# An attention block of 32 heads: new orders in the engine queues, and one subtraction moved from VectorE to GpSimd

**Profiler page.** How to read it: one execution, slowest core, us unless ns; L and a number is a source line. 1 busy time by engine, 2 the same in 40 slices (tenths; PEclk the granted TensorE clock), 3 DMA queues, 4 the chain that set the end, 5 groups by cost and what they waited for, 6 DMA issues and landing times.

```text
span 1174.8 us, 16608 instructions
## 1 busy us (share of the span) xinstructions
PE 1059.3 (90%) x5480; PEld 875.7 (75%) x5480; DVE 782.9 (67%) x1842; ACT 633.2 (54%) x1306; POOL 513.5 (44%) x506
## 2 busy tenths in 40 slices
PE   6999889998999889998999989998999989994898
PEld 3678778786878778786878768786878768784776
DVE  4668765686558765587548766587548856584576
ACT  6446753575346753476337754476337654473443
POOL 2525642465225642356225543356325643353234
PEclk8999999999999999999999999999999999997999
DMA  6352301222102401223102311123102311123001
GB/s 216 119 179 95 104 19 54 63 73 81 54 1 73 120 24 55 63 64 90 54 1 69 111 38 54 50 77 90 55 1 63 104 49 55 46 80 99 1 19 55
DMA packets 61118, 79.84 MB, mean 68 GB/s; under 512 B 5669, under 2 KB 46757, under 8 KB 60905
## 3 DMA queue, kind: packets, MB, share of 16 engines
q1 hardware_dynamic: 61032, 78.77, 21.9%
HBM read 55.69 MB, written 23.07 MB: 67 GB/s over the span
## 4 chain that ended last, share of the span: by engine, by line
PE 67%; ACT 12%; DVE 11%; issue 5%; POOL 2%; DMA 2%; SPq 1%; POOLq 0%; DVEq 0%; ACTq 0%
PE accumulators L629 18%; PE accumulators L659 15%; PE accumulators L644 15%; PE scores L589 9%; PE transposed L602 6%; ACT qr L927 2%; ACT qr L926 2%; DVE p_large L1169 2%; ACT p_large L892 2%; DVE pb_lo L1181 2%; ACT pb_hi L900 2%; PE scores L857 2%; DVE turned L1193 2%; POOL qc L1540 1%; ACT o_hi L917 1%
## 5 line engine op out<-in xcount | busy, mean ns | idle before, releaser
L1527 POOL TENSOR_SCALAR p_large<-p_large,rowinv 128x640 f32<-128x640 f32 (+3 forms) x128 | 125.8, 983 | 243.5 <-DVE rowinv L1174 243.5
L1181 DVE TENSOR_TENSOR pb_lo<-transposed,pb_hi 128x512 fp32r<-128x512 f32 (+3 forms) x256 | 138.7, 583 | 104.5 <-ACT pb_hi L900 104.5
L1536 POOL TENSOR_TENSOR qr<-qr,trig 128x512 f32<-128x512 f32 x80 | 103.4, 1293 | 229.9 <-ACT qr L927 229.9
L892 ACT ACTIVATE p_large<-p_large,negmax 128x640 f32<-128x640 f32 (+3 forms) x128 | 126.5, 988 | 140.0 <-DVE negmax L1169 140.0
L900 ACT ACTIVATE pb_hi<-transposed 128x512 fp32r<-128x512 f32 (+3 forms) x256 | 117.5, 510 | 145.5 <-PE transposed L602 143.8
L602 PE MATMUL transposed<-ident,p_large 128*128 128x128 f32 x832 | 114.3, 276 | 36.3 <-DVE pb_lo L1181 29.6
L589 PE MATMUL scores<-k_hi,q_hi 128*128 128x512 f32 (+2 forms) x384 | 140.6, 366 | 0.0
L602 PEld LDWEIGHTS transposed<-ident,p_large 128*128 128x128 f32 x832 | 95.5, 141 | 60.2 <-issue 39.3
L1540 POOL TENSOR_TENSOR qc<-qc,qr 128x512 f32<-128x512 f32 x80 | 108.6, 1358 | 63.3 <-DVE qc L1223 60.7
L1169 DVE CUSTOM_DVE_ANT_0 p_large<-scores,mask 128x640 f32<-128x640 f32 (+3 forms) x128 | 128.2, 1010 | 5.8 <-PE scores L589 4.5
L589 PE MATMUL scores<-k_hi,q_lo 128*128 128x512 f32 (+2 forms) x384 | 132.0, 344 | 0.0
(11 more groups left out here) (167 smaller groups left out, 2278.2 us busy)
## 6 DMA issues: line engine op xcount, KB each, us to landing
p_rows<-turned SPq DMA_DIRECT2D x32, 640.0 KB, 2.9
pa_lo<-p_rows SPq DMA_DIRECT2D x128, 160.0 KB, 3.2
stage<-in_L_attn_wq_dram SPq DMA_DIRECT2D x32, 256.0 KB, 2.8
stage<-in_L_attn_wo_dram SPq DMA_DIRECT2D x32, 256.0 KB, 3.5
y<-in_L_wmod_dram SPq DMA_DIRECT2D x4, 512.0 KB, 5.7
stage<-in_L_attn_wk_dram SPq DMA_DIRECT2D x8, 256.0 KB, 2.8
stage<-in_L_attn_wv_dram SPq DMA_DIRECT2D x8, 256.0 KB, 3.8
y<-in_L_wmod_dram SPq DMA_DIRECT2D x1, 2048.0 KB, 10.6
```

The lines of the kernel that those rows point to most:

```text
L892: nc.scalar.activation(row(i), row(i), ACT.Exp, bias=negmax[:, i:i + 1], scale=-1.0, accum_out=rowsum[:, i:i + 1]).then_inc(s_exp, 1)
L1181: nc.vector.tensor_tensor(pt_of(i, part, False), src, f32(pt_of(i, part, True)), ALU.subtract).then_inc(t_lo, 1)
L1527: nc.gpsimd.tensor_scalar(row(i), row(i), rowinv[:, i:i + 1], 1.0, ALU.mult, ALU.mult).then_inc(s_norm, 1)
L1536: nc.gpsimd.tensor_tensor(qr[:, s, :], qr[:, s, :], trig[:, 1, half * HALF:(half + 1) * HALF], ALU.mult).then_inc(r_sin, 1)
```

**Timings so far.**

| | before |
|---|---|
| time, median of 3 runs | 1176.93 us (1176.62 to 1178.44) |
| profiled execution, its own time | 1176.61 us |
| its span | 1174.8 us |
| TensorE busy | 1059.3 us (90%) |
| VectorE busy | 782.9 us (67%) |
| ScalarE busy | 633.2 us (54%) |
| GpSimd busy | 513.5 us (44%) |
| TensorE in the chain that ended last | 67% |

**Reference program.**

```python
h = _layernorm(x) * (1 + ca) + sa
q, k, v = rope(h @ wq), rope(h @ wk), h @ wv          # 32, 8 and 8 heads of 128
scores = einsum('bhtd,bhsd->bhts', q, repeat(k, 4)) / sqrt(128)
att = softmax(where(causal_mask, scores, -inf))
x = x + ga * ((att @ repeat(v, 4)) @ wo)
h = _layernorm(x) * (1 + cb) + sb
x = x + gb * (h @ W.T + b + lora_of_the_chosen_rank(h))
```

**Patch.** Four things are reordered, and one moves. The copies of tile 4's transposes come ahead of the swap copies and weight splits. The last projection's bank is emptied at the start of the next `front`, ahead of masks 0 and 1, and mask 4 comes ahead of the last turn. The weights are loaded and split in another order around a group's end (q, wo 3, k, v in place of wo 3, q, k, v), v's split coming earlier in `back`. The FFN weight's load is issued ahead of the last column turn. The low part of the early weights (`early_lo`) is taken by GpSimd, between normalising tiles 6 and 7. The tail's queues follow the same orders (left out below, but for GpSimd's).

```diff
@@ -429,18 +429,20 @@
         W_FIRST = [("k", 0), ("q", 0), ("v", 0)]
-        W_GROUP = [("q", 1), ("q", 2), ("wo", 0), ("q", 3), ("wo", 1), ("wo", 2), ("wo", 3)]
-        W_NEXT = [("q", 0), ("k", 0), ("v", 0)]
-        W_PER = len(W_GROUP) + len(W_NEXT)
+        W_GROUP = [("q", 1), ("q", 2), ("wo", 0), ("q", 3), ("wo", 1), ("wo", 2)]
+        W_LATE = [("q", 0), ("wo", 3), ("k", 0), ("v", 0)]
+        W_PER = len(W_GROUP) + len(W_LATE)
         def w_number(what, at, ahead=0):
             if what in W_GROUP:
                 base = len(W_FIRST) + W_GROUP.index(what) + 1 + W_PER * (at.g + ahead)
+            elif what == ("wo", 3):
+                base = len(W_FIRST) + len(W_GROUP) + (2 if at.g + ahead < GROUPS - 1 else 1) + W_PER * (at.g + ahead)
             elif at.g + ahead == 0:
                 base = W_FIRST.index(what) + 1
             else:
-                base = len(W_FIRST) + len(W_GROUP) + W_NEXT.index(what) + 1 + W_PER * (at.g + ahead - 1)
+                base = len(W_FIRST) + len(W_GROUP) + W_LATE.index(what) + 1 + W_PER * (at.g + ahead - 1)
             return base if at.turn is None else base + at.turn * W_PER
         def w_slot(what, at, ahead=0):
@@ -550,16 +552,18 @@
                 load(("wo", 1), at)
                 load(("wo", 2), at)
                 turn_columns(R * g + 2)
-                load(("wo", 3), at)
                 if g + 1 < GROUPS:
                     load(("q", 0), at, 1)
+                    load(("wo", 3), at)
                     load(("k", 0), at, 1)
+                else:
+                    load(("wo", 3), at)
+                    sp.wait_ge(r_sum, N.value("r", ("q", (3, 1)), G7))
+                    sp.wait_ge(a_taken, N.value("a", ("q", (3, 1)), G7))
+                    sp.dma_start(fw_in, ffn_w.rearrange("(o p) i -> p o i", p=P)).then_inc(f_in, 16)
                 turn_columns(R * g + 3)
-            sp.wait_ge(r_sum, N.value("r", ("q", (3, 1)), G7))
-            sp.wait_ge(a_taken, N.value("a", ("q", (3, 1)), G7))
-            sp.dma_start(fw_in, ffn_w.rearrange("(o p) i -> p o i", p=P)).then_inc(f_in, 16)
             sp.wait_ge(w_lo, w_number(("wo", 3), G7))
             sp.dma_start(stage[0:MAX_R, 0, :], ffn_a).then_inc(f_low_in, 16)
             sp.dma_start(stage[MAX_R:AG, 0, :], gate_w).then_inc(f_low_in, 16)
@@ -977,8 +981,8 @@
                     rotated_hi(("k", 1), at)
                 if h < R - 1:
                     split_hi(("q", h + 1), at)
-                else:
-                    split_hi(("wo", 3), at)
+                elif at.g + 1 < GROUPS:
+                    split_hi(("q", 0), at, 1)
                 if h or not at.first:
                     output_hi(hb, 1, at, ahead)
                 if h == 0:
@@ -987,29 +991,27 @@
             def back(h, at):
                 last = h == R - 1
-                if last:
-                    split_hi(("q", 0), at, 1)
                 exp(h, 4, at)
                 exp(h, 5, at)
+                transposed_hi(h, 4, at)
+                fill(h, 4, at)
                 if h == 1:
                     split_hi(("wo", 0), at)
                 if h == 2:
                     split_hi(("wo", 1), at)
-                fill(h, 4, at)
-                transposed_hi(h, 4, at)
                 if last:
+                    split_hi(("wo", 3), at)
                     split_hi(("k", 0), at, 1)
                 exp(h, 6, at)
                 transposed_hi(h, 5, at)
                 rotated_hi(("q", ((h + 1) % R, 0)), at, int(last))
+                if last:
+                    split_hi(("v", 0), at, 1)
                 early_hi(h, at)
                 if h == 2:
                     split_hi(("wo", 2), at)
                 exp(h, 7, at)
-                fill(h, 5, at, slice(0, 1) if last else slice(0, -1))
-                if last:
-                    split_hi(("v", 0), at, 1)
-                    fill(h, 5, at, slice(1, -1))
+                fill(h, 5, at, slice(0, -1))
                 if last:
                     rotated_hi(("k", 0), at, 1)
                 transposed_hi(h, 6, at)
...
@@ -1302,10 +1299,11 @@
             def front(h, at):
                 hb, ahead = before(h, at)
+                if h or not at.first:
+                    fill(hb, 5, at, slice(-1, None), -ahead)
                 masked(h, 0, at)
                 masked(h, 1, at)
                 if h or not at.first:
-                    fill(hb, 5, at, slice(-1, None), -ahead)
                     output_lo(hb, 0, at, ahead)
                 fill(h, 1, at)
                 masked(h, 2, at)
@@ -1321,48 +1319,45 @@
                     rotated_lo(("k", 1), at)
                 if h < R - 1:
                     split_lo(("q", h + 1), at)
-                else:
-                    split_lo(("wo", 3), at)
+                elif at.g + 1 < GROUPS:
+                    split_lo(("q", 0), at, 1)
                 turn(h, at, 0, 1, 2)
                 if h or not at.first:
                     output_lo(hb, 1, at, ahead)
                 if h == 0:
                     value_lo(0, at)
                     value_lo(1, at)
+                masked(h, 4, at)
                 turn(h, at, 3)
             def back(h, at):
                 last = h == R - 1
-                masked(h, 4, at)
                 fill(h, 2, at)
-                if last:
-                    split_lo(("q", 0), at, 1)
                 masked(h, 5, at)
                 inverse(h, 4, at)
                 fill(h, 3, at)
                 inverse(h, 5, at)
+                fill(h, 4, at, slice(0, -1))
+                transposed_lo(h, 4, at)
+                masked(h, 6, at)
+                fill(h, 4, at, slice(-1, None))
                 if h == 1:
                     split_lo(("wo", 0), at)
                 if h == 2:
                     split_lo(("wo", 1), at)
-                fill(h, 4, at, slice(0, -1))
-                transposed_lo(h, 4, at)
-                masked(h, 6, at)
-                fill(h, 4, at, slice(-1, None))
                 if last:
+                    split_lo(("wo", 3), at)
                     split_lo(("k", 0), at, 1)
                 inverse(h, 6, at)
                 masked(h, 7, at)
                 transposed_lo(h, 5, at)
                 rotated_lo(("q", ((h + 1) % R, 0)), at, int(last))
-                early_lo(h, at)
+                if last:
+                    split_lo(("v", 0), at, 1)
                 inverse(h, 7, at)
                 if h == 2:
                     split_lo(("wo", 2), at)
-                fill(h, 5, at, slice(0, 1) if last else slice(0, -1))
-                if last:
-                    split_lo(("v", 0), at, 1)
-                    fill(h, 5, at, slice(1, -1))
+                fill(h, 5, at, slice(0, -1))
                 if last:
                     rotated_lo(("k", 0), at, 1)
                 transposed_lo(h, 6, at)
...
@@ -1539,6 +1533,12 @@
                 need(pool, a_taken, N.value("a", name, at, ahead))
                 nc.gpsimd.tensor_tensor(qc[:, s, :], qc[:, s, :], qr[:, s, :], ALU.add).then_inc(r_sum, 1)
+            def early_lo(h, at):
+                n = head_number(h, at)
+                pool.wait_ge(pa_hi_done, n + 1)
+                nc.gpsimd.tensor_tensor(pa_blocks(pa_lo), f32(pa_blocks(pa_lo)), f32(pa_blocks(pa_hi)),
+                                        ALU.subtract).then_inc(pa_lo_done, 1)
+
             def scale_wo(r, at):
                 s = w_slot(("wo", r), at)
@@ -1550,8 +1550,6 @@
                     rotate(("q", (h, 1)), at)
                 if h == 0 and not at.first:
                     rotate(("k", 1), at)
-                if h == R - 1:
-                    scale_wo(3, at)
                 normalise(h, 0, at)
                 normalise(h, 1, at)
                 normalise(h, 2, at)
@@ -1565,8 +1563,11 @@
                 normalise(h, 5, at)
                 if h == 2:
                     scale_wo(2, at)
+                if last:
+                    scale_wo(3, at)
                 rotate(("q", ((h + 1) % R, 0)), at, int(last))
                 normalise(h, 6, at)
+                early_lo(h, at)
                 normalise(h, 7, at)
                 if last:
                     rotate(("k", 0), at, 1)
@@ -1609,8 +1610,12 @@
                     front(h, at)
                     back(h, at)
                 front(R - 1, at)
-            for i in range(4, 8):
-                normalise(3, i, G7)
+            normalise(3, 4, G7)
+            scale_wo(3, G7)
+            normalise(3, 5, G7)
+            normalise(3, 6, G7)
+            early_lo(3, G7)
+            normalise(3, 7, G7)
             root_and_shift(0, f_var, f_stat)
             root_and_shift(1, f_var, f_stat)
```

More of the change, by code:

```diff
@@ L1075, in _ @@
             exp(3, 4, G7)
+            exp(3, 5, G7)
+            split_hi(("wo", 3), G7)
             weight_hi(("W", 0), fw_hi[:, 0, :])
-            exp(3, 5, G7)
             weight_hi(("W", 1), fw_hi[:, 1, :])
@@ L1193, in turn @@
```

(7 more changed lines are left out.)

**Predicted.** TensorE bounds the kernel, busy 1059.3 of 1174.8 us, the rest mostly short waits on late copies. 1176.9 - 70 + 24 + 8 = 1139 us, put at 1138 for VectorE's lighter work; range 1121 to 1160 us.

**Effect.** The edit saved 2.9% of the run time.

The changed kernel takes 1143.27 us (median of 4 runs, 1141.36 to 1144.79), against 1177.6 us for the kernel before on the same chip. The ratio is 0.9708, with a 95% interval of 0.969 to 0.9726: it is faster by 34 us. The profiled execution has a span of 1140.9 us.

What follows compares the result with a forecast made beforehand.

Steps and rivals of the forecast that it cites:

- 70 us of waits taken away: TensorE's waits for tile 4, the next wq, the last projection's bank and the FFN weight go or shrink, together 70 us.
- 24 us for the remainder on GpSimd: Heads 1 and 2 of each group: early weights' remainder ready 1.5 us too late for TensorE, 16 x 1.5 = 24 us.
- 8 us for the crowded splits of head 3: Head 3: splits of wo 3 and k come together, value weight waits for wo 3's slot; 8 us added.
- The move costs TensorE's time: GpSimd needs about 3.2 us for the early remainder's 1280 columns; TensorE waits 1.5 us in heads 1 and 2, 24 us.
- VectorE's lighter load, 1 us: VectorE loses 32 x 1.48 = 47 us of work, which may take a little more away: 1138 instead of 1139 us.
- The bank's copy ahead of the masks, 18.5 us: Last projection's bank emptied ahead of the masks: takes away TensorE waits of 9.3 and 9.2 us.
- The FFN weight's load, 10.7 us: Tail: load no longer behind the column turn, its condition holds about 10.7 us sooner; 10.7 of a 13.3 us wait counted.
- Tile 4's copies: Each head: tile 4's high copy goes ahead of two ScalarE swap copies, so TensorE's 1.0 us wait goes, 29.6 us in all.
- The weights' order, 11.2 us for wq less 8 us: Group's end: next wq split one stage earlier takes away an 11.2 us wait; head 3's crowded splits add 8 us.
- I charge 1 us a group: Head 3: cost of wo 3 and k splits coming together and the value weight waiting for wo 3's slot, 8 us in all.

**Why the prediction was right in time and sign, and wrong in two of its terms.**

The prediction was 1138 us, from 70 us of waits taken away, 24 us for the remainder on GpSimd and 8 us for the crowded splits of head 3. Measured were 1143.3 us.

The main cause of the gain is that late copies and a late load no longer stop TensorE. With all the new orders but the early weights' remainder left on VectorE, the kernel took 1118.1 us, 5.1% (60 us) less than the one before; TensorE was idle for 64.8 us less and busy for 7.0 us more. The move to GpSimd then gives 2.2% (26 us) of that back. The prediction's terms for the orders gave 70 - 8 = 62 us. That this is so near 60 us is in part luck: it left out the wait for the value weight's remainder (13.9 us), which went too, and it took too little for what the weights' order adds.

**The move costs TensorE's time: right, and its size partly by luck.** The prediction took 3.2 us for GpSimd's subtraction of 1280 columns from a 1293 ns one of 512, and 1.5 us of waiting in heads 1 and 2, 24 us in all. It takes 2.93 us, and TensorE waits up to 1.4 us, 23.3 us in all. The estimate from the narrower row was 9% high: by the two durations it is about 2.1 ns a column and 0.2 us that do not grow with the columns. The Trainium skill, page "GPSIMD Engine Reference", section "3.1 Elementwise — side-by-side cycle accounting", has about 2.6 cycles per element for this operation; at the page's 1.2 GHz an estimate by it is 2.8 us for 1280 columns, and the trace's 2.93 us agrees with it within 6%. With only this moved and every order as before, the kernel took 1191.1 us, 1.0% longer, and TensorE waited 17.8 us for it, 1.0 us at a time. The prediction's sum was made from rows of those orders, and there the 24 us are too much. In the new orders the wait is 1.4 us, since TensorE arrives earlier (see tile 4 below).

**VectorE's lighter load, 1 us: not seen.** The prediction counted 47 us less work for VectorE. With the move alone its busy time fell by 35 us, and in the new orders by 31 us, since other subtractions of VectorE take longer beside GpSimd's: those of the output weights took 9 us more. No wait of TensorE was seen to shrink because VectorE had less to do. With the move alone the wait for the value weight's remainder fell from 13.9 to 7.0 us, but because that subtraction no longer started behind an addition of GpSimd that was under way, and took 0.69 in place of 1.66 us.

**The bank's copy ahead of the masks, 18.5 us: right.** With it put back alone, both waits returned (9.7 and 9.2 us) and the time rose by 1.7%, 20 us.

**The FFN weight's load, 10.7 us: right.** In the kernel before the addition that its condition waits for ended at 1062.7 us and the load was issued at 1073.5 us. With the load put back behind the last column turn alone TensorE waited 13.7 us for it again, and the time rose by 0.9%, 10 us (sure to about 4 us).

**Tile 4's copies, "the wait goes", 29.6 us: too large.** 6.0 us of the wait stayed, and with the old order put back alone the time rose by 0.9%, 10 us, though 25.7 us of waits came back. Two things stand between the two numbers, and the prediction has neither.

The first is that beside the new remainder on GpSimd this wait is in part a cover. In heads 1 and 2 the chain that ends with that remainder starts from the scores of tile 6, ahead of the wait for tile 4, so a TensorE that arrives there earlier waits there longer. The prediction counted the two as separate terms of the sum. With tile 4's copies late again the wait for the early remainder was 18.0 us in place of 23.3 us, and with only the move made in the old orders 17.8 us. So the cover is worth 5.3 us.

The second is the clock that TensorE is granted: with tile 4's copies late it was at 1.2 in place of 2.4 GHz in two short stretches of the groups, against seven in the changed kernel, and TensorE was busy for 4.5 us less. In which waits these stretches come is not explained by these runs. Spans of one group without such a stretch put tile 4's order at about 2 us a group, 16 us in all as an estimate.

**The weights' order, 11.2 us for wq less 8 us: nothing is left of it that can be seen.** With the old order of the weights in the changed kernel it took 1141.5 us, a ratio of 0.9676 to the kernel before where the changed one has 0.9708. The wait for wq's remainder did go, and that for wv's too, but the wait for wk's came. The step that failed is "I charge 1 us a group": it is a wait of 2.0 us and a clock. The timeline of the changed kernel shows both (start, duration, engine; wk_lo and wo_lo are the remainders of wk and wo):

```profile
664.20 0.78 DVE L1257 TENSOR_TENSOR wo_lo<-stage,wo_hi 128x512 fp32r<-128x512 f32 x1
...
664.51 1.60 POOL L1534 TENSOR_TENSOR qc<-qc,qr 128x512 f32<-128x512 f32 x1
664.90 1.75 DVE L1257 TENSOR_TENSOR wk_lo<-stage,wk_hi 128x512 fp32r<-128x512 f32 x1
...
666.80 1.31 PE L648 MATMUL accumulators<-h_hi,wk_hi 128*128 128x512 f32 x4 [2.03 <-DVE wk_lo L1257]
...
667.91 1.91 PE L648 MATMUL accumulators<-h_lo,wk_hi 128*128 128x512 f32 x4
...
671.21 1.07 PE L648 MATMUL accumulators<-h_hi,wq_hi 128*128 128x512 f32 x4
```

wk's remainder stands behind wo 3's now, meets an addition of GpSimd and takes 1.75 in place of 0.68 us. TensorE waits 2.03 us for it, and then four matmuls take 1.91 us, where four soon after them take 1.07 us. What the clock costs lies in busy time, and no list of waits shows it: TensorE is busy 1069.7 us against 1063.3 us with the old order of the weights, and so the 6.3 us that it waits less for weights are gone.

The time came out 5 us above the forecast, within its range, as the tile 4 and weight terms were too good and the gains left out were smaller than that. How the single parts share the gain is not a sum: the four parts put back one by one account for 10 + 20 + 10 - 4 = 36 us and the move for -26 us, 10 us together, where the whole change wins 34 us. Part of the 24 us between them is the cover of tile 4 and the clock, which each single run moves as well; the rest was not taken apart. Two parts of the change were never put back: mask 4 ahead of the last turn, and the tail's other orders. TensorE's wait for GpSimd's normalised tiles, 6.7 us before and 1.5 us after, stayed at 0.3 us or less in every kernel with one order put back. So its fall belongs to what they all kept, in part at least; mask 4 is the likeliest, and that is not shown.

**What to carry to other kernels.**

Moving work from a busy engine to an idle one pays only if the slower engine still delivers before its reader comes: find the reader and its time first, and count the reader's other waits upstream, since one wait may be hiding another. In queues that run strictly in order, put first what the bound engine reads next, even if it is short: one copy in each head, moved ahead of two masks, was worth 20 us here. After a change, compare the bound engine's busy time as well as its waits; where it grew with the same instructions, look at its clock.

**What the runs showed of the hardware.**

**VectorE's subtraction can wait for an operation of GpSimd, and the other way round.** VectorE's subtraction of a 128 x 512 weight, with both inputs in SBUF, has one duration in the kernel before for wk and another for wv (ns: least, median, most), and in the changed kernel the two have changed places. Before:

```profile
L1260 DVE TENSOR_TENSOR wk_lo<-stage,wk_hi x8: 681/681/682, 26.0 to 944.4; 128x512 fp32r<-128x512 f32 x8
```

```profile
L1260 DVE TENSOR_TENSOR wv_lo<-stage,wv_hi x8: 1660/1665/1775, 36.1 to 951.1; 128x512 fp32r<-128x512 f32 x8
```

After:

```profile
L1257 DVE TENSOR_TENSOR wk_lo<-stage,wk_hi x8: 680/1750/1753, 25.8 to 925.8; 128x512 fp32r<-128x512 f32 x8
```

```profile
L1257 DVE TENSOR_TENSOR wv_lo<-stage,wv_hi x8: 678/680/1775, 35.9 to 930.3; 128x512 fp32r<-128x512 f32 x8
```

The long ones run beside an operation of GpSimd, and end about 0.55 us behind it (in the timeline above, the addition ends at 666.11 us and wk_lo at 666.65 us). The remainders of tiles 4 to 7, with one input in PSUM, take at most 693 ns in both kernels, whatever GpSimd does. GpSimd is held up too: its additions that take 1.29 us alone take 1.60 us when they start during the subtraction of wk or wo (the one at 664.51 us above). The Trainium skill, page "SBUF — State Buffer", section "Who interferes with whom", says that a VectorE instruction with two SBUF inputs contends with a GpSimd instruction that reads SBUF, over a port pair that is "an exclusive lock", and that the order of issue decides who blocks. These rows agree with it: of the pairs in the timeline above the second to start is the long one, 1.60 us for the addition behind wo_lo and 1.75 us for wk_lo behind the addition.

**Behind a wait of 2.0 us, and even of 1.4 us, TensorE can be granted half its clock.** The changed kernel by windows, each with its length, the busy time of TensorE, of its weight loads, VectorE, ScalarE and GpSimd with their instructions, TensorE's granted clock, DMA share and GB/s:

```profile
662.00:666.00 4.00, 2.60 (x14) 1.69 (x13) 4.00 (x7) 3.96 (x8) 3.66 (x3) 1.00 0.66 164
666.00:668.00 2.00, 1.20 (x5) 1.01 (x6) 2.00 (x5) 0.81 (x3) 1.12 (x2) 0.91 0.48 142
668.00:670.00 2.00, 2.00 (x6) 1.56 (x5) 1.99 (x4) 2.00 (x3) 0.30 (x1) 0.50 0.41 120
670.00:672.00 2.00, 2.00 (x8) 1.61 (x7) 0.16 (x1) 1.35 (x3) 2.00 (x1) 0.73 0.36 103
672.00:676.00 4.00, 4.00 (x20) 3.30 (x19) 1.34 (x2) 1.78 (x4) 3.92 (x4) 1.00 0.05 14
```

The granted clock is 1.00 up to the wait of 2.03 us and 0.50 behind it (1.2 in place of 2.4 GHz), while TensorE is busy without a gap, and is back at 1.00 after 672 us. Such a wait does not always bring the clock down. Of the seven waits of 2.0 us for wk_lo in the changed kernel five have a stretch at 0.50 behind them, and two have not; the first row is behind one of the two. The second row is behind a wait of 1.4 us for pa_lo, the early weights' remainder, at 387.6 us; there is one more like it at 882.9 us, and fourteen such waits have none:

```profile
409.00:412.00 3.00, 3.00 (x14) 2.44 (x14) 2.99 (x6) 2.32 (x3) 1.39 (x2) 1.00 0.38 109
...
388.00:391.00 3.00, 3.00 (x13) 2.91 (x13) 2.52 (x9) 0.90 (x2) 2.92 (x3) 0.50 0.32 87
```

With the early weights' remainder back on VectorE it was three of seven waits for wk_lo, of 2.0 us and more, and with tile 4's copies put back two of seven, of 1.9 us. In the kernel before the seven waits for wv_lo are also 2.0 us long, and the clock is 1.00 from 100 to 1070 us. What decides it was not tried here. With the old order of the weights put back in the changed kernel the longest wait for wk_lo is 0.4 us, the clock is 1.00 from 100 to 1050 us, and the products with wk are at 390 and 393 ns in the mean in place of 455 and 458 ns.
